# First attention's last sample inside the second attention's first step, weight maxima by PE and DVE

### Which function is being tuned?

```python
x = x + jnp.tanh(g_xattn[0]) * _L0_xattn_ref(_layernorm(x, axis=-1), ctx_1024, mask_BxS2_ff1, ...)   # causal, key mask
x = x + jnp.tanh(g_ffn[0]) * _L0_ffn_ref(_layernorm(x, axis=-1), ternary_weight, bias, act_scale)       # ternary layer
x = x + jnp.tanh(g_xattn[1]) * _L1_xattn_ref(_layernorm(x, axis=-1), ctx_1024, ctx_1024, ...)          # one key/value head
x = x + jnp.tanh(g_ffn[1]) * _L1_ffn_ref(_layernorm(x, axis=-1), W_fc, b_fc, A_fc, B_fc, W_proj, ...)   # 256 -> 1024 -> 256
x = x + jnp.tanh(g_xattn[2]) * _L2_xattn_ref(_layernorm(x, axis=-1), ctx_1024, ctx_1024, ...)          # relative positions
x = x + jnp.tanh(g_ffn[2]) * _L2_ffn_ref(_layernorm(x, axis=-1), ...)                                   # LoRA experts
x = x + jnp.tanh(g_xattn[3]) * _L3_xattn_ref(_layernorm(x, axis=-1), ctx_1024, ctx_1024, attn_mask, ...)
x = x + jnp.tanh(g_ffn[3]) * _L3_ffn_ref(_layernorm(x, axis=-1), gate_w, gate_b, w1, w2)                # 32 experts

def fake_quant_weight(w, bits=8):          # used for W_fc and W_proj in _L1_ffn_ref
    qmax = 2.0 ** (bits - 1) - 1
    scale = jnp.max(jnp.abs(w)) / qmax
    wq = jnp.clip(jnp.round(w / scale), -qmax - 1, qmax) * scale
    return w + jax.lax.stop_gradient(wq - w)

# _L0_ffn_ref, the ternary layer
x_int = jnp.clip(jnp.round(x / scale), -QB, QB)
return jnp.einsum('bsi,oi->bso', x_int * scale, ternary_weight - 1.0) + bias
```

### Which lines change?

The step 8 of stage 0 is taken out. Its work on sample 7 (weighing, turning the heads, transposing and projecting the output, normalising and adding) is handed as functions to the second attention's step 0, which calls them where its own previous sample would stand. The ternary ticks go on without a gap (k = 8 is now step 0 of stage 2, where it was step 8 of stage 0), so that each later tick lies one step of stage 2 later. The maxima over partitions leave POOL: at tick 6 PE transposes the two columns of maxima and DVE takes the maximum of each row, at tick 7 a matmul with a matrix of ones spreads both to all partitions. In stage 2 POOL's wide additions begin at sample NB-2 instead of NB-3.

```diff
@@ -357,7 +356,7 @@
 
         def projected_by(k):
 
-            return min(k + 2, NB) if k < NB else k + 1
+            return min(k + 2, NB) if k < NB else k + 2
 
...
@@ -566,7 +565,7 @@
             if not exists(m):
                 return
             pe.wait_ge(S["tern_copied"], m + 1)
-            pe.wait_ge(S["v_ready"], k + 1 if k <= NB else k)
+            pe.wait_ge(S["v_ready"], k + 1)
             wait(pe, S["lora_kept"], shown(k - 2, LORA_PAIRS))
             if m == 0:
                 pe.wait_ge(S["set_dve"], 1)
...
@@ -680,12 +679,16 @@
                 i = b - 3
                 dve.tensor_reduce(amax[:, i:i + 1], wide_weights[i], AX.X, ALU.max, apply_absolute_value=True)\
                    .then_inc(S["amax_ready"], 1)
-            if st == 0 and b == 7:
-                for i in range(2):
-                    dve.wait_ge(S["set_red"], i + 1)
-                    scale, inv = amax[:, 4 + i:5 + i], amax[:, 6 + i:7 + i]
-                    dve_then(dve, dve.tensor_scalar(scale, amax[:, 2 + i:3 + i], 1.0 / QB, None, ALU.mult))
-                    dve.reciprocal(inv, scale).then_inc(S["scale_ready"], 1)
+            if (st, b) == (0, MAXIMA_AT):
+
+                dve.wait_ge(S["set_red"], 1)
+                dve.tensor_reduce(amax[0:2, 2:3], ps[0:2, 6, 0:P], AX.X, ALU.max).then_inc(S["amax_ready"], 1)
+                dve.wait_ge(S["amax_ready"], 3)
+                dve.tensor_scalar(am_any[0:2, :], ident[0:2, 0:2], amax[0:2, 2:3], None, ALU.mult).then_inc(S["amax_ready"], 1)
+            if (st, b) == (0, MAXIMA_AT + 1):
+                dve.wait_ge(S["set_red"], 2)
+                dve_then(dve, dve.tensor_scalar(amax[:, 4:6], ps[:, 6, 0:2], 1.0 / QB, None, ALU.mult))
+                dve.reciprocal(amax[:, 6:8], amax[:, 4:6]).then_inc(S["scale_ready"], 2)
             if st == 2 and 0 <= b < 3:
                 for i in (2 * b, 2 * b + 1):
                     round_weights(dve, *divmod(i, 3))
@@ -774,7 +777,21 @@
             act.mul(lora_sum[:, 2 * i * SB:2 * (i + 1) * SB], ps[:, 6:8, :].rearrange("p g n -> p (g n)"), 2.0)\
                .then_inc(S["lora_kept"], 1)
 
-        VALUE_BIAS_AT = NB + 2
+        MAXIMA_AT, VALUE_BIAS_AT = 6, NB + 2
+
+        def maxima(pe, k):
+
+            if k == MAXIMA_AT:
+                pe.wait_ge(S["v_ready"], projected_by(k))
+                pe.wait_ge(S["tern_added"], shown(k - 2))
+                pe.wait_ge(S["lora_kept"], LORA_PAIRS)
+                pe.wait_ge(S["amax_ready"], 2)
+                pe.transpose(ps[0:2, 6, 0:P], amax[:, 0:2], ident[:, :]).then_inc(S["set_red"], 1)
+            if k == MAXIMA_AT + 1:
+                pe.wait_ge(S["v_ready"], projected_by(k))
+                pe.wait_ge(S["tern_added"], shown(k - 2))
+                pe.wait_ge(S["amax_ready"], 4)
+                pe.matmul(ps[:, 6, 0:2], ones[0:2, :], am_any[0:2, :], start=True, stop=True).then_inc(S["set_red"], 1)
 
...
@@ -809,7 +826,7 @@
                 weights_in(pe, 7)
 
 
-        SET_DVE_ALL = 4 + 2 + 4 + 6 + KT
+        SET_DVE_ALL = 4 + 1 + 4 + 6 + KT
...
@@ -847,7 +864,7 @@
                     pe.wait_ge(S["x_added"], at(st, m) - 2)
                 elif a == 1:
 
-                    pe.wait_ge(S["x_added"], NB - 1 if m == 0 else NB)
+                    pe.wait_ge(S["x_added"], NB - 1 + m // 2)
                 elif a == 3 and m == 0:
 
                     pe.wait_ge(S["x_added"], at(4, NB - 2))
...
@@ -876,7 +893,7 @@
                 wait(pe, S["q_ready"], M(m))
                 wait(pe, S["k_ready"], N(m))
                 if a < 2:
-                    wait(pe, S["tern_copied"], shown(m - 3) if a == 0 else shown(NB - 2 + m))
+                    wait(pe, S["tern_copied"], shown(m - 3) if a == 0 else shown(NB - 3 + max(m, 1)))
                 elif m < 2:
...
@@ -891,11 +908,13 @@
 
                 wait(pe, S["v_ready"], N(m))
                 if a < 2:
-                    k = m - 1 if a == 0 else NB + m
+                    k = NB * a + m - 1
                     if a == 0 and m == 0:
                         pe.wait_ge(v_loaded, 16)
                     wait(pe, S["tern_added"], NB - 3 if a and m == 0 else shown(k - 2))
                     wait(pe, S["lora_kept"], shown(k - 2, LORA_PAIRS))
+                    if a == 1:
+                        pe.wait_ge(S["set_dve"], 4 + 1)
                     if k > VALUE_BIAS_AT:
                         pe.wait_ge(S["bv_added"], 2)
                 elif m == 0:
...
@@ -955,7 +974,7 @@
 
                     wait(pe, S["x_added"], b)
                     if b != NB - 2:
-                        pe.wait_ge(S["xT_ready"], b + 3 - (b == NB - 1))
+                        pe.wait_ge(S["xT_ready"], b + 3)
                     last = pe.matmul(ps[:, 4, 0:H * (HD + 1)], later_k[:, :], v1[:, s, :, 0:HD + 1],
...
@@ -982,8 +1001,9 @@
 
             def step(b, s):
                 o = 1 - s
-                k = b if a == 0 else b + NB + 1
+                k = NB * a + b
                 beside = a == 0 or a == 1 and b >= 0
+                ends, m = (own, b - 1) if exists(b - 1) else (earlier if b == 0 else (), NB - 1)
                 if exists(b):
                     score(b, s, 0)
...
@@ -994,6 +1014,8 @@
                     transpose_in(b + 1, o)
                 if exists(b + 1):
                     project_k(b + 1)
+                if a == 0 and b == MAXIMA_AT + 1:
+                    pe.wait_ge(S["amax_ready"], 3)
                 if beside:
                     tern_product(pe, k)
                 if a == 3 and b >= 0:
@@ -1010,25 +1032,26 @@
                     score(b, s, 1)
                 if exists(b + 1) and b >= 0:
                     transpose_in(b + 1, o)
-                if exists(b - 1):
-                    weigh(b - 1, o)
+                if ends:
+                    ends[0](m, o)
                 if exists(b + 1) and not (b < 0 and a == 0):
                     project_q(b + 1, o)
-                if exists(b - 1):
-                    turn_heads(b - 1)
+                if ends:
+                    ends[1](m)
                 if exists(b + 1) and b >= 0:
                     project_v(b + 1, o)
                 if exists(b):
                     turn_probs(b, 0)
-                if exists(b - 1):
-                    transpose_out(b - 1, o)
+                if ends:
+                    ends[2](m, o)
                 if exists(b):
                     turn_probs(b, 1)
                 if b == NB and st + 1 in GROUPED:
                     group_transpose(pe, st + 1, 0, 0)
-                if exists(b - 1):
-                    project_out(b - 1, o)
+                if ends:
+                    ends[3](m, o)
                 if beside:
+                    maxima(pe, k)
                     tern_turn(pe, k)
                     lora_pair(pe, k)
                     if k == VALUE_BIAS_AT:
@@ -1037,7 +1060,8 @@
                     pe.wait_ge(S["q_ready"], M(b) + 2)
                     pe.wait_ge(S["k_ready"], N(b) + 2)
                     five_turn(pe, b + DRAIN_TICK + 1, 5, 0)
-            return step
+            own = (weigh, turn_heads, transpose_out, project_out)
+            return step, own
 
...
@@ -1066,7 +1090,7 @@
                        .then_inc(S["xT_ready"], 1)
                 if a == 3 and b >= 0:
                     five_exp(act, b + 3)
-                if exists(b - 1):
+                if exists(b - 1) or a == 1 and b == 0:
                     act.wait_ge(S["o_done"], N(b))
                     wait(act, S["h_turned"], N(b) - 1)
...
@@ -1161,8 +1186,8 @@
                     five_weigh(dve, b + 3)
                 if beside and not exists(b):
                     tern_add(dve, k)
-                if exists(b - 1):
-                    normalise(b - 1, o)
+                if ends:
+                    ends[0](m, o)
                 if b == NB and st + 1 in GROUPED:
                     group_apply(dve, st + 1, 0, 0, 1)
                 if exists(b + 1):
...
@@ -1176,15 +1201,8 @@
                         wait(dve, S["s_done"], 2 * M(b))
                         dve.tensor_tensor(kT[:, o, :, :], ps[:, 5, D:2 * D].rearrange("p (t n) -> p t n", t=KT),
                                           bc(key_scale[:, b + 1, :], KT, 1), ALU.mult).then_inc(S["k_ready"], 1)
-                if exists(b - 1):
-                    dve.wait_ge(S["oT_done"], N(b))
-                    wait(dve, S["y_done"], N(b) - 2)
-                    dve.tensor_copy(oT[:, o, :, :], ps[:, 7, 0:D].rearrange("p (k n) -> p k n", k=KT))\
-                       .then_inc(S["oT_ready"], 1)
-                    dve.wait_ge(S["y_done"], N(b))
-                    wait_bias(dve, st, b - 1)
-                    dve.scalar_tensor_tensor(xs(b - 1), ps[:, 4, 0:D], gate(st), xs(b - 1), ALU.mult, ALU.add)\
-                       .then_inc(S["x_added"], 1)
+                if ends:
+                    ends[1](m, o)
                 if a < 3:
                     ln_ahead(dve, st, b, s)
...
@@ -1199,6 +1217,14 @@
```

(38 more changed lines are left out.)

### What did one profiled run look like?

How to read it: one execution, slowest core, us unless ns; L and a number is a source line. 1 busy time by engine, 2 the same in 40 slices (tenths; PEclk the granted TensorE clock), 3 DMA queues, 4 the chain that set the end, 5 groups by cost and what they waited for, 6 DMA issues and landing times.

```text
span 744.6 us, 16175 instructions; the slowest of 8 cores (734.1 to 744.6 us)
## 1 busy us (share of the span) xinstructions
PE 622.5 (84%) x6506; PEld 451.0 (61%) x6506; DVE 399.3 (54%) x941; ACT 277.1 (37%) x521; POOL 244.8 (33%) x347
## 2 busy tenths in 40 slices
PE   6999896898988999899988888989975996656655
PEld 5777774687865758777777667777754432222223
DVE  2778883587875212677676846877664231010112
ACT  1545543245444232454554323664631321111110
POOL 2165447313864312343443323221013431121112
PEclk9999998599999999999999989999995897576579
DMA  7980000000030000000000009600006899999991
GB/s 215 281 307 7 1 2 0 1 2 1 1 114 1 0 1 1 1 2 2 3 2 3 3 4 317 246 1 3 1 2 236 267 324 347 348 347 347 345 341 65
DMA packets 12074, 83.66 MB, mean 112 GB/s; under 512 B 3392, under 2 KB 4800, under 8 KB 7360
## 3 DMA queue, kind: packets, MB, share of 16 engines
q1 hardware_dynamic: 8128, 80.65, 32.1%
q0 software_dynamic: 2560, 1.06, 0.6%
q10 hardware_dynamic: 1312, 0.92, 0.5%
HBM read 79.99 MB, written 1.05 MB: 109 GB/s over the span
## 4 chain that ended last, share of the span: by engine, by line
PE 50%; DMA 17%; DVE 13%; issue 11%; ACT 5%; POOL 4%; ACTq 0%; DVEq 0%; POOLq 0%
DMA weights_early<-in_experts 10%; DMA expert_slot<-in_experts 6%; PE ps L1305 4%; PE ps L866 4%; PE ps L938 4%; PE ps L1842 4%; PE ps L1831 4%; PE ps L930 4%; DVE nm L1146 3%; PE ps L979 2%; PE ps L1251 2%; DVE probs L1151 2%; ACT wide L1450 2%; PE ps L2063 2%; PE ps L2044 2%
## 5 line engine op out<-in xcount | busy, mean ns | idle before, releaser
L2145 DVE COPY o_part<-ps 128x256 f32<-128x256 f32 x32 | 13.6, 425 | 115.9 <-PE ps L2063 109.8
L2012 POOL DMA_DIRECT2D o_all<-o_part x64 | 32.1, 506 | 120.7 <-DVE o_part L2145 120.5
L1146 DVE TENSOR_REDUCE nm<-ps 128x8 f32<-128x1024 f32 x48 | 58.5, 1219 | 18.4 <-PE ps L930 18.2
L930 PEld LDWEIGHTS ps<-kT,qm 32*128 32x128 f32 x768 | 48.6, 193 | 21.6 <-issue 21.6
L1151 DVE TENSOR_TENSOR probs<-ps,nm 128x1024 f32<-128x1024 f32 x48 | 58.8, 1224 | 1.7
L930 PE MATMUL ps<-kT,qm 32*128 32x128 f32 x768 | 57.9, 290 | 0.0
L300 POOL TENSOR_TENSOR veps<-mv,const 128x1 f32<-128x1 f32 x48 | 11.0, 229 | 141.8 <-DVE mv L295 134.5
L938 PE MATMUL ps<-const,probs 128*128 128x128 f32 x384 | 53.5, 286 | 3.5 <-ACT probs L1055 3.4
L1055 ACT ACTIVATE probs<-probs 128x1024 f32<-128x1024 f32 x48 | 49.7, 1056 | 14.0 <-DVE probs L1151 14.0
L938 PEld LDWEIGHTS ps<-const,probs 128*128 128x128 f32 x384 | 46.1, 148 | 7.3 <-ACT probs L1055 5.9
L1108 ACT COPY probs<-ps 128x1024 f32<-128x1024 f32 x48 | 48.0, 1027 | 6.4 <-PE ps L938 6.0
(11 more groups left out here) (272 smaller groups left out, 1424.3 us busy)
## 6 DMA issues: line engine op xcount, KB each, us to landing
weights_early<-in_experts SPq DMA_DIRECT2D x12, 2048.0 KB, 27.8
expert_slot<-in_experts SPq DMA_DIRECT2D x8, 2048.0 KB, 41.7
wide<-in_experts SPq DMA_DIRECT2D x3, 2048.0 KB, 32.8
weights_mid<-in_experts SPq DMA_DIRECT2D x3, 2048.0 KB, 36.2
after_slot<-in_experts SPq DMA_DIRECT2D x3, 2048.0 KB, 40.5
groups_slot<-in_experts SPq DMA_DIRECT2D x3, 2048.0 KB, 42.3
weights_early<-in_weights SPq DMA_DIRECT2D x1, 2377.5 KB, 28.5
weights_early<-in_weights SPq DMA_DIRECT2D x1, 2180.0 KB, 17.6
```

The lines of the kernel that those rows point to most:

```text
L930: last = pe.matmul(ps[:, g, j * P:(j + 1) * P], qm[rows, s, j % 2, j // 2, :], kT[rows, s, j // 2 % KEY_TILES[a], :], start=False, stop=Tr ...
L1146: dve.tensor_reduce(most, scores, AX.X, ALU.max).then_inc(S["max_done"], 1)
L2012: eng.dma_start(o_all[CT * t + e:CT * t + e + 1, :, :], o_part[CT * t:CT * t + NB, i:i + 1, :])\
```

### How long did it take before?

| | before |
|---|---|
| time, median of 3 runs (lowest to highest) | 748.11 us (746.86 to 752.49) |
| the profiled execution's own time | 746.44 us |
| its span, slowest core (all cores) | 744.6 us (734.1 to 744.6) |
| busy PE / DVE / ACT / POOL | 84% / 54% / 37% / 33% of the span |
| mean granted TensorE clock by core | 0.899 to 0.921 |

### What happened to the run time?

The edit saved 0.65% of the run time.

| | before | changed |
|---|---|---|
| time, median of 13 runs each (lowest run) | 748.11 us (744.15) | 742.82 us (739.78) |
| ratio, 95% interval | | 0.9935 (0.9916 to 0.9953) |
| the profiled execution, its span | 746.44 us, 744.6 us | 742.82 us, 741.0 us |

The kernel is 0.65% faster, about 4.9 us. The forecast was 12.5 us, at least 7.

The account below looks back on a forecast made before the run. PE was taken to set the pace while fed, broken by POOL's reductions. The stretch falls from 46.0 to 32.5 us, 13.5 less; about 1 us lost to late additions leaves net 12.5: 735.5 us, range 730 to 741.

Parts of the forecast that it names:

- POOL's two reductions: Around step 7, first attention: busy 0.72 us, but 5.61 and 6.76 us pass around them; PE waits behind that.
- the drain step of the first attention: After the pause: 14.1 us, run mostly at 1.2 GHz; the change puts its matmuls into the next step.
- The sum of 32.5 us: Step 7, opening projections and joined step together, against 46.0 us from 103.7 to 149.7 us: 13.5 us less.
- the step that waited for the reductions: Step 7 of the first attention: 17.3 us with PE busy for 10.66, expected at 13.5 us.
- the second attention's opening projections: Now exposed, about 5.5 us: 18 matmuls, some 2 us, the rest waiting for DVE and ACT.
- the joined step: Ternary work, both score halves and the drain add up to one ordinary step: 13.5 us.
- the joined step might run at 1.2 GHz: Strongest opposing case: clock falls after the exposed projections, step over 25 us; with late additions 749 us; no separate chance.
- POOL's late additions: Wide-weight additions start a sample later; 3.71 us of POOL slack before the feed-forward stage's first statistics goes, about 1 us lost.
- All of it lies on the path, and later stages and expert loads follow the compute: After the changed stretch: the whole 13.5 us saving was expected to carry through the later stages.

### Why was the prediction wrong?

The main cause: later stages, which the change does not touch, got longer and took the gain back. By the second attention's first output the change had won 11.3 us (median core; 14.3 on the slowest core of each profile). Some 260 us later, in the drain of the third attention (its last outputs and the start of the fourth), 5.6 of them were lost again (55.8 to 61.4 us; 3.9 on the slowest core). The drain's work is the same, but PE did it at 1.2 GHz for longer. The change adds 13 instructions to PE's stream. A pause of up to 1.45 us that PE makes at one place of that stream, waiting for nothing that the profile shows, thereby slid from behind the transposes of the heads' results to ahead of them. Before, it lay inside a wait for DVE; now it comes ahead of that wait, which is 1.50 us long. Behind the two, the clock stayed at half on seven of eight cores for 10.2 us, where before it had done so on four cores for 3.4.

That the place of the pause makes the drain long was shown by shifting PE's stream: the kernel before with 12 more PE instructions at its start had the pause ahead of the transposes and took 61.3 us there, the changed kernel with 40 more had no pause and took 55.1. The pause accounts for about 4 of the 5.6 us (57.5 to 61.4 on cores whose clock had already fallen at an earlier wait of the drain). The rest is that the clock fell at that earlier wait on seven cores instead of five; why it did is open. With 21 idle matmuls put into the drain's two waits the clock stayed at 2.4 GHz through all of it, the drain took 54.6 us and the changed kernel 0.985 of the time before (0.980 to 0.990) instead of 0.9935, 11 us, which is close to the 12.5 us forecast.

Point by point:

- That POOL's two reductions cost far more than their 0.72 us and hold up PE, and that the drain step of the first attention and the step behind it ran at a low clock because of it: right. With the reductions alone taken off POOL, 6.2 of the 11.3 us came, and the kernel took 0.9954 of the time before. For the idle time around them the Trainium skill ("GPSIMD Engine Reference", section 2.1) has a reason, a load of about 6 us before the first use of a freshly loaded kernel. The 5.61 us that the trace before has ahead of the reductions agree in size; the 6.76 us behind them are not named there, and no run here shows what POOL did in either.
- The sum of 32.5 us for the step that waited for the reductions, the second attention's opening projections and the joined step, against 46.0: right in direction, and cautious. They took 29.6 us: 13.6 (13.5 forecast), 4.6 (5.5) and 11.4 (13.5). Two to three microseconds of that went to the following step, 12.7 us instead of 10.2, in which DVE now rounds weights (two operations of 1.2 us); whether that is the reason was not tried.
- That the joined step might run at 1.2 GHz after the exposed opening: it did not, the granted clock was 1.00 throughout.
- About 1 us lost to POOL's late additions: the added wait was sized rightly (PE idle 2.72 instead of 1.69 us), and the two cores whose clock came back behind it lost no more than that (19.5 and 19.6 us to the feed-forward stage, against 18.5). On the other six the clock stayed low, the stretch took 22.0 to 22.2 us, and the one behind it 1.8 more. With the additions alone put back these 1.8 us and most of the 3.7 were gone, so this term was 5 us and not 1. But putting them back was worse by 5.6 us in the second attention's steps, since they then met DVE's rounding (5.43 us instead of 1.22); the delay is a price of the joined step.
- "All of it lies on the path, and later stages and expert loads follow the compute": this is the step that failed. The later stages did not keep their length. Of the 11.3 us, 0.3 went in the second attention's steps, 3.7 at its end, 1.8 in the feed-forward stage and the third attention, 5.6 in the drain; 0.7 came back.

The 4.9 us that were measured are more than the roughly zero that this leaves for the median core, because the slowest of eight cores is timed and before the eight lay further apart (PE's last matmul at 730.7 to 741.3 us, after 729.3 to 737.3), and because two single executions can't tell gains of this size: over the 12 runs of the changed kernel that the ratio counts, the median core's span was 736.9 us, 3.3 less than in the profiled one. How much of the 11.3 us an ordinary run loses in each stretch is therefore known only roughly.

What stays open: that the pause is a fetch of instructions is not shown, only that its place goes with the count of instructions. The Trainium skill ("Runtime: NRT & Kernel Launch", section "Instruction fetch mechanics") says that an engine's instructions come in blocks of 256 and that crossing into a block is mostly hidden. The burst of 128 short passes, in which the pause now falls, is 256 instructions in 1.3 us; if the pause is such a crossing, it was not hidden there. Why the pause did not show with 40 instructions more, where the same count falls 20 passes earlier in the burst, is not known either. Why the core that kept 55.1 us escaped is told only in part: it had the pause, but its clock had not fallen at the wait before it.

### What carries over to other kernels?

A gain ahead of unchanged code is not passed on by itself: compare the lengths of the later stages, stretch by stretch and core by core, before a local sum is called a gain in the end. Where the same stretch runs at full clock on some cores and partly at half on others (here 52.5 to 57.5 us for the same instructions), fill its waits with idle matmuls before comparing versions; here that made it 54.4 to 54.7 us on every core. A few instructions more can move a pause far behind them: here 12 PE instructions at the start moved one 420 us later by six passes. Look for "issue" idle time at a burst of very short instructions.

### What did the runs show of the hardware?

- PE pauses for up to 1.45 us at one place of its instruction stream, in or just behind a burst of 128 passes of 128x32; 12 to 13 instructions more slid the pause back by 6 to 7 passes, and with 53 more it did not show.
- With a pause of 0.72 to 1.45 us ahead of a wait of 1.50 us, the drain took 58.1 to 61.8 us on cores whose clock had fallen at an earlier wait, and 54.2 to 57.5 without the pause. Behind pause and wait, 16 passes of 32x128 took 2.08 us instead of 1.16, and the granted clock was 0.50 for 10.2 us on core 0 of the changed kernel.
- A DVE tensor_scalar over 128x2048 f32 took 5.43 us instead of 1.22 while POOL ran a tensor_tensor of 4.53 us over the same size.
